# Cross-attention on one core: the row factors turned as whole 128x128 tiles, the mask tiles of a step made in one GpSimd instruction

## The chip, the cores and the metric

One NeuronCore of one Trainium2 chip runs the whole program. The metric is the device time of one execution in microseconds (us). The engines are TensorE (PE; PEld is its weight load), VectorE (DVE), ScalarE (ACT), GpSimd (POOL) and SyncE (SP, which issues DMAs). They run their own instruction streams in order and wait for each other with semaphores.

## The reference, cut to what matters

B = 8 batches, S = 512 tokens, D = 512, 16 heads of 32 columns. The change lies in the attention alone; all is float32.

```
q, k, v = split(LN(x) @ Wq.T + bq), split(ctx @ Wk.T + bk), split(ctx @ Wv.T + bv)
scores  = q @ k.T / sqrt(32)
scores  = where(mask == 0, -1e9, scores) + attn_bias     # mask [8,1,512,512], bias [1,16,512,512]
out     = softmax(scores) @ v
x       = x + out @ Wo.T + bo
x       = x + static_ffn(LN(x)) + routed_ffn(LN(x))      # untouched here
```

## The kernel before, in words

Three stages follow each other: `project` (q, k, v, a mask tensor `pos`, split feed-forward weights), `attend`, `blend` (output projection and feed-forward). Only `attend` changes.

**Steps and rounds.** One step of `attend` takes 128 queries of one batch against its 512 keys, for a group of four heads (`HG` = 4). 16 steps (`j`: four batches of four query tiles) make a round, two rounds a head group, eight rounds the stage: 128 steps. Two steps, an even and the odd one after it, are a pair, 256 queries; there are 64 pairs.

**What a step does.** GpSimd (L706) writes `pos - bias` into `t_s`, one 128x512 tile for each head. TensorE makes the scores of the four heads (L739) in `ps_s`, which has room for one step only. DVE (L829) reads `ps_s` and the GpSimd tile, writes their sum back over the tile and keeps its row minimum. ACT (L880) takes the exponential in place and sums the row into `total`. A step later TensorE turns the tiles (L750, four 128x128 transposes for each head), DVE (L836) and ACT (L867) copy the turned tiles out of PSUM to `pT`, and TensorE multiplies them with v (L764) into `ps_o`. `t_s` has four slots, so GpSimd may write step j only once the tiles of step j-4 are turned.

**Who makes which mask tile.** In the odd steps 1, 3, 5, 7, 9 and 11 of a round (`DVE_NBM`) GpSimd makes three tiles only. For the fourth, DVE subtracts the bias in `ps_s` itself (L814) and adds `pos` in its L829. These are called split steps here, and a pair with one a split pair: six of the eight pairs of a round, 48 in all. The other 16 pairs (steps 12 to 15) are plain.

**The row factors.** In an even step DVE inverts the eight row sums of the pair before (L849: 128x8). In the odd step after it TensorE spreads them over the heads' 32 rows (`spread`, L773): eight matmuls, for each head and query tile one with the reciprocal column, broadcast to 32 columns, as the stationary side against the identity. Each writes 32 rows of `ps_s`, bank 0, so it waits until DVE has read the first score tile of that step. ACT copies the result out (L886), and DVE multiplies it onto `ps_o` (L856).

**The order on the engines** is written out in the code. DVE, in a step: four L829, two copies L836, then in an even step L849 and L856. TensorE, in a step: scores, turns of heads 0 and 1, in an odd step `spread`, some L764, turns of heads 2 and 3, the rest of L764; the scores of a step wait until all four L829 of the step before are done. GpSimd also issues the loads of the next head group's bias (L693), one in each of the last four steps of every second round.

Of the kernel before, what the change touches and what calls it, by code (L numbers as in the profile page):

```python
# [17 lines left out]
P = 128  # L18
# [3 lines left out]
ALU = mybir.AluOpType  # L22
# [6 lines left out]
DK = D // H  # L29
# [495 lines left out]
def attend(nc, ident, bias, q_d, k_d, v_d, pos_d, att_d, x, wo_d, bo, rawU, rawV, kept, ahead):  # L525
# [13 lines left out]
    with ExitStack() as ctx:  # L539
        def sb(name, shape, dt=F32):  # L540
            return ctx.enter_context(nc.sbuf_tensor("a_" + name, shape, dt))
# [8 lines left out]
        t_s = sb("t_s", [P, NN, HG, S])  # L550
        nmax = sb("nmax", [P, NN, HG])
        pT = sb("pT", [P, 2, HG, NT, HALF])
        total = sb("total", [P, 2, 2, HG])
        rinv = sb("rinv", [P, 2, 2, HG])
        r_rows = sb("r_rows", [P, 2, HALF])
        y = sb("y", [P, 2, S])

# [51 lines left out]
        def nbm_by_dve(j, i):  # L609
            return i == HG - 1 and j in DVE_NBM  # L610
# [7 lines left out]
        def tiles(at):  # L618

            return HG * (QR * at[0] + at[1])  # L620
# [68 lines left out]
        @block.gpsimd  # L689
        def _(pool):  # L690
            def load_bias(hg, qt):
                rows = slice(qt * P, (qt + 1) * P)
                pool.dma_start(bias_rows(0, HG, qt), bias[0, hg * HG:(hg + 1) * HG, rows, :].rearrange("h p n -> p h n")) \  # L693
                    .then_inc(bias_in[qt], 16)

            def step(hg, g, j, half):
                b, qt = j // GQ, j % GQ
                if qt == 0:
                    pool.wait_ge(pos_in[b], 16 * g + 16)
                if half == 0 and b == 0:  # L700
                    wait_bias(pool, hg, qt)
                for i in range(HG):
                    if nbm_by_dve(j, i):
                        continue
                    pool.wait_ge(turned, tiles((g, j)) + i + 1)
                    pool.tensor_tensor(out=t_s[:, j % NN, i:i + 1, :], in0=pos_rows(b, qt, qt + 1), in1=bias_rows(i, i + 1, qt),  # L706
                                       op=ALU.subtract).then_inc(nbm_pool, 1)

            halves = B // NG
            for hg in range(NC):  # L710
                for half in range(halves):
                    g = hg * halves + half
                    for j in range(QR):
                        step(hg, g, j, half)
                        if hg < NC - 1 and half == halves - 1 and j >= QR - GQ:
                            pool.wait_ge(nbm_pool, count(lambda j, i: not nbm_by_dve(j, i), (g, j), HG - 1))
                            load_bias(hg + 1, j % GQ)
            pool.wait_ge(kept.x_in, 16)
            pool.wait_ge(kept.bo_in, 16)
            for t in range(NT):  # L720
                pool.tensor_tensor(out=kept.x1[:, 0, t, :], in0=kept.x1[:, 0, t, :], in1=kept.bo_r[:, :], op=ALU.add) \
                    .then_inc(kept.xb_done, 1)

        @block.tensor
        def _(pe):
            pe.sem_inc(turned, NN * HG)

            def step(g, j, more):
                if more:
                    b, qt = j // GQ, j % GQ  # L730
                    if qt == 0:
                        pe.wait_ge(qk_in[b], 32 * g + 32)
                    if at := lagged(g, j, 1):
                        pe.wait_ge(summed, tiles(at) + HG)
                    if at := half_end(g, j, 3):
                        pe.wait_ge(rows_kept, half(at) + 1)
                    for i in range(HG):
                        rows = slice(i * DK, (i + 1) * DK)
                        pe.matmul(ps_s[:, i, :], q[rows, b, qt * P:(qt + 1) * P], k[rows, b, :],  # L739
                                  start=True, stop=True).then_inc(scored, 1)  # L740
                def turn(at, i):
                    if i == 0:
                        need(pe, kept_act, 2 * quad(at))
                    elif i == 2:
                        pe.wait_ge(kept_act, 2 * quad(at) + 1)
                    else:
                        need(pe, kept_dve, 2 * quad(at) - 2 + (i + 1) // 2)
                    pe.wait_ge(exped, tiles(at) + i + 1)
                    for kt in range(NT):
                        last = pe.transpose(ps_t[:, BANK[i], kt * P:(kt + 1) * P],  # L750
                                            t_s[:, at[1] % NN, i, kt * P:(kt + 1) * P], ident[:, :])
                    last.then_inc(turned, 1)

                def weigh(at, kt):
                    b, h = at[1] // GQ, at[1] % GQ // 2
                    if kt == 0:
                        if h == 0:
                            pe.wait_ge(v_in[b], 16 * at[0] + 16)
                        need(pe, y_done, half(at))
                        pe.wait_ge(kept_dve, 2 * quad(at) + 2)  # L760
                        pe.wait_ge(kept_act, 2 * quad(at) + 2)
                    for i in range(HG):
                        rows = slice(i * DK, (i + 1) * DK)
                        last = pe.matmul(ps_o[rows, :], v[:, b, kt, rows],  # L764
                                         pT[:, h, i, kt, :], start=kt == 0, stop=kt == NT - 1)
                    last.then_inc(weighed, 1)

                def spread(at):
                    pe.wait_ge(inverted, half(at) + 1)
                    pe.wait_ge(summed, tiles((g, j)) + 1 if more else TR * ROUNDS)  # L770
                    for n in range(2):
                        for i in range(HG):
                            last = pe.matmul(ps_s[i * DK:(i + 1) * DK, 0, n * P:(n + 1) * P],  # L773
                                             rinv[:, at[1] // 2 % 2, n, i:i + 1].broadcast_to([P, DK]),
                                             ident[:, :], start=True, stop=True)
                    last.then_inc(rows_turned, 1)

                at = lagged(g, j, 1)
                if at:
                    turn(at, 0)  # L780
                    turn(at, 1)
                if ended := half_end(g, j, 2):
                    spread(ended)
                if older := half_end(g, j, 3):
                    weigh(older, 2)
                if at:
                    turn(at, 2)
                    turn(at, 3)
                if ended:
                    weigh(ended, 0)  # L790
                    weigh(ended, 1)
                if older:
                    weigh(older, 3)

            walk(pe, step, 3)
# [13 lines left out]
        def _(dve):  # L809
# [28 lines left out]
            def step(g, j, more):  # L838
                if more:
                    for i in range(HG):  # L840
                        row_min(g, j, i)
                if at := lagged(g, j, 1):
                    keep(at, 1)
                    keep(at, 3)
                if at := half_end(g, j, 1):
                    p = at[1] // 2 % 2
                    dve.wait_ge(exped, tiles(at) + HG)
                    need(dve, rows_turned, half(at) - 1)
                    dve.reciprocal(rinv[:, p, :, :], total[:, p, :, :]).then_inc(inverted, 1)  # L849
                if at := half_end(g, j, 3):  # L850
                    p, h = at[1] // GQ % 2, at[1] % GQ // 2
                    dve.wait_ge(weighed, NT * (half(at) + 1))
                    dve.wait_ge(rows_kept, half(at) + 1)
                    if h == 0:
                        dve.wait_ge(y_out[p], 16 * (NG // 2 * at[0] + at[1] // GQ // 2) + 16)
                    dve.tensor_tensor(out=y[:, p, h * HALF:(h + 1) * HALF], in0=ps_o[:, :], in1=r_rows[:, at[1] // 2 % 2, :],  # L856
                                      op=ALU.mult).then_inc(y_done, 1)
# [4 lines left out]
        def _(act):  # L862
# [6 lines left out]
            def step(g, j, more):  # L869
# [3 lines left out]
                for i in range(HG):  # L873
                    if i == 2 and at:
                        keep(at, 2)
                    if more:
                        act.wait_ge(summed, tiles((g, j)) + i + 1)
                        if j % 2 == 0 and i == 0:
                            need(act, inverted, half((g, j)) - 1)
                        act.activation(t_s[:, j % NN, i, :], t_s[:, j % NN, i, :], ACT.Exp, scale=-1.0,  # L880
                                       bias=nmax[:, j % NN, i:i + 1], accum_out=total[:, j // 2 % 2, j % 2, i:i + 1]) \
                            .then_inc(exped, 1)
                    if i == 0 and (ended := half_end(g, j, 2)):
                        act.wait_ge(rows_turned, half(ended) + 1)
# [711 lines left out]
```

## Time and profile before

| | |
|---|---|
| median of 3 runs | 1870.3 us (1870.19 to 1871.78) |
| the profiled execution, its own time | 1870.34 us |
| its span, first to last instruction | 1868.5 us |
| busy share of the span | PE 97%, DVE 56%, POOL 47%, ACT 43% |
| attention stage | from about 312 us to 914 us of the span |

Slices 8 to 19 of the page's 40 are the attention; there PE, DVE, POOL and ACT all stand at 8 or 9 tenths. After it PE alone is at 9. A busy PE is not a PE at its peak: ends of matmuls are modelled, and a wait shorter than that overlap is not seen as idle time. So the stage is read from the starts of instructions.

### The profile page before, as it was taken

Reading aid. Unit: us, or ns where it says so; the run is one execution under the profiler, and the core shown is the slowest. Engines: PE = TensorE matmul, PEld = TensorE weight load, DVE = VectorE, ACT = ScalarE, POOL = GpSimd, SP = SyncE. Lnnn points to the kernel's source line nnn. Section 1 sums busy time; section 2 is a strip of 40 time slices with the busy share of each in tenths; the row PEclk is TensorE's granted clock in tenths of the full one; section 3 lists DMA queues with packets and bytes.
Section 4 is the critical chain, followed back from the end, with each engine's and each line's share of the span. In section 5 each row is a group of like instructions: output and inputs, shape, how many; then the busy total and the mean of one; then the engine's idle time right before and its main releaser. Section 6 shows DMA issues by size and latency. Waiting matters only on the chain.

```text
span 1868.5 us, 31638 instructions
## 1 busy us (share of the span) xinstructions
PE 1817.4 (97%) x11736; PEld 1357.8 (73%) x11736; DVE 1044.4 (56%) x2431; ACT 797.2 (43%) x1750; POOL 876.1 (47%) x702
## 2 busy tenths in 40 slices
PE   6999998999999999999899999999999999999999
PEld 5888886555555555555587888888888888888887
DVE  5555554998999899899764423334233342333311
ACT  3222222888888888888522312213122121221210
POOL 1211113999999999999432132231322313223121
PEclk9999998999999999999999999999999999999999
DMA  8888888635434433541334453554535545355453
GB/s 295 296 295 311 313 312 305 246 128 181 137 112 173 144 117 131 187 136 47 105 136 141 167 193 118 193 185 169 192 116 193 186 169 192 115 191 187 149 187 130
DMA packets 198153, 340.12 MB, mean 182 GB/s; under 512 B 10609, under 2 KB 52209, under 8 KB 197489
## 3 DMA queue, kind: packets, MB, share of 16 engines
q1 hardware_dynamic: 194736, 325.50, 50.5%
q0 software_dynamic: 3264, 12.58, 1.9%
q8 instruction: 96, 1.57, 0.3%
q14 instruction: 57, 0.46, 0.1%
HBM read 268.84 MB, written 69.21 MB: 181 GB/s over the span
## 4 chain that ended last, share of the span: by engine, by line
PE 49%; DVE 1%; ACT 0%; issue 0%; DVEq 0%
PE n_ps_h L1493 18%; PE n_ps_y L1514 18%; PE n_ps_m L1417 9%; PE n_ps_y L1417 3%; PE n_ps_m L1411 1%; DVE k_x L1263 0%; DVE h_bias L1182 0%; DVE k_x L1118 0%; PE n_ps_y L1411 0%; PE n_ps_h L1466 0%; PE n_ps_h L1469 0%; DVE h_k L1191 0%; DVE n_stats L1121 0%; DVE h_q L1205 0%; ACT L1373 0%
## 5 line engine op out<-in xcount | busy, mean ns | idle before, releaser
L1090 POOL TENSOR_TENSOR n_g_l<-h_pos,n_g_h 128x512 fp32r<-128x512 f32 x128 | 175.3, 1370 | 609.4 <-DVE n_g_h L1271 609.4
L880 ACT ACTIVATE a_t_s<-a_t_s,a_nmax 128x512 f32<-128x512 f32 x512 | 364.3, 715 | 16.1 <-DVE a_nmax L829 15.9
L1493 PE MATMUL n_ps_h<-n_zT_h,n_w 128*128 128x512 f32 x1024 | 337.9, 391 | 0.0
L829 DVE CUSTOM_DVE_ANT_0 a_t_s<-a_ps_s,a_t_s 128x512 f32<-128x512 f32 x464 | 295.3, 687 | 45.8 <-PE a_ps_s L739 28.6
L750 PEld LDWEIGHTS a_ps_t<-ident,a_t_s 128*128 128x128 f32 x2048 | 221.2, 142 | 136.7 <-issue 108.8
L706 POOL TENSOR_TENSOR a_t_s<-a_pos,a_bias_t 128x512 f32<-128x512 f32 x256 | 317.8, 1271 | 0.2
L1514 PE MATMUL n_ps_y<-n_w,n_g_h 128*128 128x512 f32 x1024 | 316.6, 390 | 0.0
L1373 ACT ACTIVATE h_pos<-n_ps_h 128x512 f32<-128x512 f32 x128 | 75.5, 597 | 522.0 <-PE n_ps_h L1493 521.9
L750 PE MATMUL a_ps_t<-ident,a_t_s 128*128 128x128 f32 x2048 | 281.5, 281 | 0.3 <-ACT a_pT L867 0.3
L1271 DVE CAST n_g_h<-h_pos 128x512 fp32r<-128x512 f32 x128 | 54.4, 427 | 388.4 <-ACT h_pos L1373 388.4
L1493 PEld LDWEIGHTS n_ps_h<-n_zT_h,n_w 128*128 128x128 f32 x1024 | 192.9, 188 | 39.9
L1514 PEld LDWEIGHTS n_ps_y<-n_w,n_g_h 128*128 128x128 f32 x1024 | 191.2, 188 | 38.9
L1493 PE MATMUL n_ps_h<-n_zT_l,n_w 128*128 128x512 f32 x512 | 199.7, 390 | 0.0
L1514 PE MATMUL n_ps_y<-n_w,n_g_l 128*128 128x512 f32 x512 | 199.3, 389 | 0.0
L867 ACT ACTIVATE a_pT<-a_ps_t 128x512 f32<-128x512 f32 x256 | 151.6, 592 | 75.5 <-PE a_ps_t L750 75.4
L836 DVE COPY a_pT<-a_ps_t 128x512 f32<-128x512 f32 x256 | 164.3, 683 | 1.8 <-PE a_ps_t L750 1.8
L739 PE MATMUL a_ps_s<-h_k,h_q 32*128 32x512 f32 x1024 | 146.9, 643 | 17.8 <-DVE a_nmax L829 10.8
L764 PE MATMUL a_ps_o<-a_pT,a_v 128*32 128x256 f32 x2048 | 149.9, 388 | 0.0
L343 POOL TENSOR_TENSOR p_wf_l<-p_wf,p_wf_h 128x2048 fp32r<-128x2048 f32 x8 | 37.0, 4628 | 185.9 <-ACT p_wf_h L463 185.9
L706 POOL TENSOR_TENSOR a_t_s<-a_pos,h_bias 128x512 f32<-128x512 f32 x96 | 119.6, 1270 | 0.0
L1493 PEld LDWEIGHTS n_ps_h<-n_zT_l,n_w 128*128 128x128 f32 x512 | 96.6, 189 | 19.8
L1514 PEld LDWEIGHTS n_ps_y<-n_w,n_g_l 128*128 128x128 f32 x512 | 96.1, 188 | 20.1
(181 smaller groups left out, 2662.9 us busy)
## 6 DMA issues: line engine op xcount, KB each, us to landing
n_w<-wf_d SPq DMA_DIRECT2D x256, 512.0 KB, 4.0
a_pos<-pos_d SPq DMA_DIRECT2D x24, 1024.0 KB, 6.3
a_bias_t<-in_bias POOLq DMA_DIRECT2D x9, 1024.0 KB, 6.8
p_x_raw<-in_x SPq DMA_DIRECT2D x8, 1024.0 KB, 10.2
p_m_raw<-in_mask SPq DMA_DIRECT2D x8, 1024.0 KB, 12.8
k_d<-p_k_s SPq DMA_DIRECT2D x8, 1024.0 KB, 12.2
pos_d<-p_pos SPq DMA_DIRECT2D x8, 1024.0 KB, 10.5
v_d<-p_v_s SPq DMA_DIRECT2D x32, 256.0 KB, 5.3
```

The costliest lines, as they stand in the source:

```text
L706: pool.tensor_tensor(out=t_s[:, j % NN, i:i + 1, :], in0=pos_rows(b, qt, qt + 1), in1=bias_rows(i, i + 1, qt), op=ALU.subtract).then_inc(n ...
L739: pe.matmul(ps_s[:, i, :], q[rows, b, qt * P:(qt + 1) * P], k[rows, b, :], start=True, stop=True).then_inc(scored, 1)
L750: last = pe.transpose(ps_t[:, BANK[i], kt * P:(kt + 1) * P], t_s[:, at[1] % NN, i, kt * P:(kt + 1) * P], ident[:, :])
L764: last = pe.matmul(ps_o[rows, :], v[:, b, kt, rows], pT[:, h, i, kt, :], start=kt == 0, stop=kt == NT - 1)
L829: dve.tensor_tensor_reduce(t_s[:, j % NN, i:i + 1, :], ps_s[:, i:i + 1, :], added, 1.0, 3.0e38, ALU.add, ALU.min, nmax[:, j % NN, i:i + 1] ...
L836: dve.tensor_copy(dst, src).then_inc(kept_dve, 1)
L867: act.activation(dst, src, ACT.Copy).then_inc(kept_act, 1)
L880: act.activation(t_s[:, j % NN, i, :], t_s[:, j % NN, i, :], ACT.Exp, scale=-1.0, bias=nmax[:, j % NN, i:i + 1], accum_out=total[:, j // 2 ...
L1090: pool.tensor_tensor(out=g_l[:, f % NG, :], in0=g_f[:, f % NG, :], in1=g_h[:, f % NG, :].bitcast(F32), op=ALU.subtract).then_inc(g_low, 1)
L1417: last = pe.matmul(dst, stationary, moving, start=start and n == 0, stop=stop and n == len(passes) - 1)
L1493: last = pe.matmul(ps_h[:, f % 2, :], stationary, moving, start=i == 0, stop=i == len(passes) - 1)
L1514: last = pe.matmul(ps_y[:, t, :], gs[i], w2[:, f % NW, j, :], start=f == 0 and m == 0, stop=f == NF - 1 and m == 2)
```

## The change

`total` gets a last axis of one, and the reciprocals go into `r_cols`, where each stands 32 times side by side: one DVE reciprocal of 128x256 in place of 128x8. The tile of a query tile, 128 queries by 4 heads x 32 columns, is then turned by one 128x128 transpose, two for a pair, in place of eight 32-row matmuls. GpSimd makes the three or four tiles of a step in one instruction, with `pos` broadcast over the heads; it waits for the last of the tiles of step j-4, and its semaphore rises by three or four at once. The very first step of the stage keeps its four single instructions.

```diff
-        total = sb("total", [P, 2, 2, HG])
-        rinv = sb("rinv", [P, 2, 2, HG])
+        total = sb("total", [P, 2, 2, HG, 1])
+        r_cols = sb("r_cols", [P, 2, 2, HG, DK])
...
-                for i in range(HG):
-                    if nbm_by_dve(j, i):
-                        continue
-                    pool.wait_ge(turned, tiles((g, j)) + i + 1)
-                    pool.tensor_tensor(out=t_s[:, j % NN, i:i + 1, :], in0=pos_rows(b, qt, qt + 1), in1=bias_rows(i, i + 1, qt),
-                                       op=ALU.subtract).then_inc(nbm_pool, 1)
+                n = HG - nbm_by_dve(j, HG - 1)
+                for first, end in ((0, n),) if g + j else ((i, i + 1) for i in range(n)):
+                    pool.wait_ge(turned, tiles((g, j)) + end)
+                    pool.tensor_tensor(out=t_s[:, j % NN, first:end, :],
+                                       in0=pos_rows(b, qt, qt + 1).broadcast_to([P, end - first, S]),
+                                       in1=bias_rows(first, end, qt), op=ALU.subtract).then_inc(nbm_pool, end - first)
...
                     for n in range(2):
-                        for i in range(HG):
-                            last = pe.matmul(ps_s[i * DK:(i + 1) * DK, 0, n * P:(n + 1) * P],
-                                             rinv[:, at[1] // 2 % 2, n, i:i + 1].broadcast_to([P, DK]),
-                                             ident[:, :], start=True, stop=True)
+                        last = pe.transpose(ps_s[:, 0, n * P:(n + 1) * P],
+                                            r_cols[:, at[1] // 2 % 2, n, :, :].rearrange("p h k -> p (h k)"), ident[:, :])
...
-                    dve.reciprocal(rinv[:, p, :, :], total[:, p, :, :]).then_inc(inverted, 1)
+                    dve.reciprocal(r_cols[:, p, :, :, :], total[:, p, :, :, :].broadcast_to([P, 2, HG, DK])) \
+                        .then_inc(inverted, 1)
```

TensorE in an odd step, before: scores, turns of heads 0 and 1, the spread, turns of heads 2 and 3, the products with v.

```order
L739 MATMUL a_ps_s<-h_k,h_q 128x512 x4
L750 MATMUL a_ps_t<-ident,a_t_s 128x128 x8
L773 MATMUL a_ps_s<-ident,a_rinv 32x128 x8
L750 MATMUL a_ps_t<-ident,a_t_s 128x128 x8
L764 MATMUL a_ps_o<-a_pT,a_v 32x256 x8
```

The same place on TensorE in the changed kernel.

```order
L739 MATMUL a_ps_s<-h_k,h_q 128x512 x4
L750 MATMUL a_ps_t<-ident,a_t_s 128x128 x8
L772 MATMUL a_ps_s<-ident,a_r_cols 128x128 x2
L750 MATMUL a_ps_t<-ident,a_t_s 128x128 x8
L764 MATMUL a_ps_o<-a_pT,a_v 32x256 x8
```

Nothing moved; the eight narrow matmuls became two of the same shape as their neighbours.

DVE at the end of an even step, before: the two copies, the reciprocal, the multiplication onto `ps_o`, and the first row minimum of the odd step.

```order
L836 COPY a_pT<-a_ps_t 128x4x128 x2
L849 RECIPROCAL a_rinv<-a_total 128x8
L856 TENSOR_TENSOR a_y<-a_ps_o,a_r_rows 128x256
L829 ISA a_t_s,a_nmax<-a_ps_s,a_t_s 128x512
L829 ISA a_nmax 128x1
```

The same place on DVE in the changed kernel.

```order
L834 COPY a_pT<-a_ps_t 128x4x128 x2
L847 RECIPROCAL a_r_cols<-a_total 128x256
L855 TENSOR_TENSOR a_y<-a_ps_o,a_r_rows 128x256
L827 ISA a_t_s,a_nmax<-a_ps_s,a_t_s 128x512
L827 ISA a_nmax 128x1
```

The reciprocal keeps its place and has 256 columns where it had 8.

GpSimd at the end of a head group (steps 10 to 13 of its second round), before: tiles of single heads, and the first bias loads. `h_bias` is the bias tile of query tile 0, `a_bias_t` holds the others.

```order
L706 TENSOR_TENSOR a_t_s<-a_pos,a_bias_t 128x512 x10
L706 TENSOR_TENSOR a_t_s<-a_pos,h_bias 128x512 x4
L693 DMA h_bias<-in_bias 128x4x512
L706 TENSOR_TENSOR a_t_s<-a_pos,a_bias_t 128x512 x4
L693 DMA a_bias_t<-in_bias 128x4x512
```

The same place on GpSimd in the changed kernel.

```order
L705 TENSOR_TENSOR a_t_s<-a_pos,a_bias_t 128x2048
L705 TENSOR_TENSOR a_t_s<-a_pos,a_bias_t 128x1536
L705 TENSOR_TENSOR a_t_s<-a_pos,h_bias 128x2048
L693 DMA h_bias<-in_bias 128x4x512
L705 TENSOR_TENSOR a_t_s<-a_pos,a_bias_t 128x2048
L693 DMA a_bias_t<-in_bias 128x4x512
```

A step is one row now, and the loads stand behind the same steps as before.

## Rows read from the trace of the kernel before

**Rows 1.** Windows over the stage: us, busy us (instructions) by engine, clock, DMA.

```profile
316.00:912.00 596.00, 580.77 (x6112) 334.08 (x6116) 536.89 (x1453) 516.35 (x1342) 585.63 (x478) 0.99 0.42 144
```

**Rows 2.** Timeline, DVE, steps 70 and 71: start us, us, instruction, idle before.

```profile
641.97 0.69 DVE L829 CUSTOM_DVE_ANT_0 a_t_s<-a_ps_s,a_t_s 128x512 f32<-128x512 f32 x1 [0.19 <-PE a_ps_s L739]
...
644.42 1.28 DVE L836 COPY a_pT<-a_ps_t 128x512 f32<-128x512 f32 x2
645.62 0.19 DVE L849 RECIPROCAL a_rinv<-a_total 128x8 f32<-128x8 f32 x1
645.73 0.37 DVE L856 TENSOR_TENSOR a_y<-a_ps_o,a_r_rows 128x256 f32<-128x256 f32 x1
646.23 0.69 DVE L829 CUSTOM_DVE_ANT_0 a_t_s<-a_ps_s,a_t_s 128x512 f32<-128x512 f32 x1
...
649.05 0.69 DVE L829 CUSTOM_DVE_ANT_0 a_t_s<-a_ps_s,a_pos 128x512 f32<-128x512 f32 x1 [0.29 <-DVE a_ps_s L814]
...
651.16 0.69 DVE L829 CUSTOM_DVE_ANT_0 a_t_s<-a_ps_s,a_t_s 128x512 f32<-128x512 f32 x1 [0.21 <-PE a_ps_s L739]
```

**Rows 3.** Timeline, PE, the odd split step 71.

```profile
644.89 1.14 PE L739 MATMUL a_ps_s<-h_k,h_q 32*128 32x512 f32 x8
...
647.07 0.64 PE L773 MATMUL a_ps_s<-ident,a_rinv 128*32 128x128 f32 x16
647.64 1.09 PE L750 MATMUL a_ps_t<-ident,a_t_s 128*128 128x128 f32 x8
648.67 1.07 PE L764 MATMUL a_ps_o<-a_pT,a_v 128*32 128x256 f32 x16
649.85 1.14 PE L739 MATMUL a_ps_s<-h_k,h_q 32*128 32x512 f32 x8
```

**Rows 4.** Timeline, PE, the plain pair of steps 78 and 79.

```profile
677.29 1.14 PE L739 MATMUL a_ps_s<-h_k,h_q 32*128 32x512 f32 x8
...
685.32 1.07 PE L764 MATMUL a_ps_o<-a_pT,a_v 128*32 128x256 f32 x16
686.33 1.14 PE L739 MATMUL a_ps_s<-h_k,h_q 32*128 32x512 f32 x8
```

**Rows 5.** Timeline, DVE, first row minimum of steps 32 and 64.

```profile
464.12 0.69 DVE L829 CUSTOM_DVE_ANT_0 a_t_s<-a_ps_s,a_t_s 128x512 f32<-128x512 f32 x1 [0.47 <-POOL a_t_s L706]
...
612.54 0.69 DVE L829 CUSTOM_DVE_ANT_0 a_t_s<-a_ps_s,a_t_s 128x512 f32<-128x512 f32 x1 [0.85 <-PE a_ps_s L739]
```

**Rows 6.** Timeline, POOL, end of a head group.

```profile
591.68 0.77 POOL L693 DMA_DIRECT2D h_bias<-in_bias  x1 [0.30 <-POOL a_t_s L706]
...
610.70 4.99 POOL L706 TENSOR_TENSOR a_t_s<-h_pos,h_bias 128x512 f32<-128x512 f32 x4
```

**Rows 7.** Waits, 316 to 912 us: total us, times, longest.

```profile
DVE a_t_s L829 <- issue: 7.2, 17, 0.5
```

**Rows 8.** Groups by form: busy us, mean ns, idle before.

```profile
L849 DVE RECIPROCAL a_rinv<-a_total 128x8 f32<-128x8 f32 x64 | 12.3, 192 | 0.0
...
L1196 DVE RECIPROCAL n_coef<-n_coef 128x4 f32<-128x4 f32 x8 | 1.4, 178 | 0.3
```

**Rows 9.** Timeline, DVE, L856 alone and in front of a ready L829.

```profile
469.74 0.37 DVE L856 TENSOR_TENSOR a_y<-a_ps_o,a_r_rows 128x256 f32<-128x256 f32 x1
470.03 0.68 DVE L829 CUSTOM_DVE_ANT_0 a_t_s<-a_ps_s,a_t_s 128x512 f32<-128x512 f32 x1
...
913.68 0.42 DVE L856 TENSOR_TENSOR a_y<-a_ps_o,a_r_rows 128x256 f32<-128x256 f32 x1 [2.20 <-PE a_ps_o L764]
```

**Rows 10.** Timeline, ACT, the copy of turned head 0 in step 71.

```profile
646.65 0.60 ACT L867 ACTIVATE a_pT<-a_ps_t 128x512 f32<-128x512 f32 x1 [0.36 <-PE a_ps_t L750]
```

**Rows 11.** Groups of the page, GpSimd at 2048 columns in the first stage.

```profile
L343 POOL TENSOR_TENSOR p_wf_l<-p_wf,p_wf_h 128x2048 fp32r<-128x2048 f32 x8 | 37.0, 4628 | 185.9 <-ACT p_wf_h L463 185.9
```

**Rows 12.** Timeline, POOL, from step 2 on.

```profile
323.10 8.67 POOL L706 TENSOR_TENSOR a_t_s<-h_pos,a_bias_t 128x512 f32<-128x512 f32 x7 [0.56 <-DMA a_bias_t<-in_bias]
```

**Rows 13.** Timeline, DVE, first row minimum of step 2.

```profile
326.40 0.69 DVE L829 CUSTOM_DVE_ANT_0 a_t_s<-a_ps_s,a_t_s 128x512 f32<-128x512 f32 x1 [0.19 <-PE a_ps_s L739]
```

More of the change, by code:

```diff
@@ L880, in step @@
                         act.activation(t_s[:, j % NN, i, :], t_s[:, j % NN, i, :], ACT.Exp, scale=-1.0,
-                                       bias=nmax[:, j % NN, i:i + 1], accum_out=total[:, j // 2 % 2, j % 2, i:i + 1]) \
+                                       bias=nmax[:, j % NN, i:i + 1], accum_out=total[:, j // 2 % 2, j % 2, i, :]) \
                             .then_inc(exped, 1)
```

## The prediction

> **What bounds the kernel now.** I read the stage by its windows, then the timelines of one pair of steps on TensorE, DVE and ACT, and last the ends of the head groups. The windows show GpSimd busy for 585.63 of 596.00 us [rows 1], so at first sight it sets the pace. It does not, or only barely: away from the ends of head groups the pace comes from TensorE and DVE together.
>
> The split pair of steps 70 and 71 shows it. The first row minimum starts at 641.97 in the even step, at 646.23 in the odd one, at 651.16 in the next pair [rows 2]: 4.26 + 4.93 = 9.19 us. The even 4.26 is TensorE's, which issues its groups without a hole until the scores of step 71 at 644.89 [rows 3]; DVE starts on them 1.34 us later. The odd 4.93 is DVE's: its last row minimum of the step ends at 649.05 + 0.69, with the read of the minimum behind it, and the scores of step 72 follow at 649.85 [rows 2, 3]. TensorE waited there: its last products with v took 648.67 to 649.85, 1.18 us [rows 3], and the same products in a plain pair 1.01 us, 685.32 to 686.33 [rows 4]. So 0.17 us of TensorE in a split odd step are free already. In a plain pair nothing waits for DVE's own subtraction; scores to scores over the pair is 686.33 - 677.29 = 9.04 us [rows 4], all of it TensorE.
>
> GpSimd falls behind only where it issues bias loads. From the first row minimum of step 32 to that of step 64 are 148.42 us [rows 5]; twelve split and four plain pairs are 12 x 9.19 + 4 x 9.04 = 146.4. So about 2.0 us are lost per head group, at its end.
>
> **The change part by part.** Sums stand against the profiled execution's own 1870.34 us, 1.8 above its span; the median of the runs is 1870.3, so what is saved in the profile is taken off the median.
>
> *The spread on TensorE.* Spread to next turn takes 647.64 - 647.07 = 0.57 us [rows 3]. Eight transposes have their starts about 0.12 apart (1.09 us less the 0.28 that a single one is long, over seven gaps), so two cost 0.23. The gain in the step is at most 0.34, because the spread may not start earlier than now: DVE's first row minimum ends at 646.23 + 0.69, its read adds 0.08, and 647.07 lies 0.07 behind that [rows 2, 3]. The turn of head 2 then meets the next gate: ACT's copy of head 0 ends at 646.65 + 0.60 = 647.25 [rows 10], with a semaphore's 0.1 that is 647.35 in place of 647.64. I take 0.30.
> In a split odd step this is worth nothing: TensorE comes earlier to scores that wait for DVE, whose chain of 4.93 has no part in it. In a plain pair it is worth its 0.30.
>
> Here the Trainium skill speaks for more: TensorEngine Tiling (Array Packing), Key Properties, says that a change of the tiling mode drains TensorE. The page would let the whole 0.57 go but for the two transposes; the rows put DVE's minimum where the drain was, so the sum stays at 0.30.
>
> *The reciprocal on DVE.* 256 columns for 8. What does a further column cost? L856, 256 columns, takes 0.42 us when DVE was idle before it [rows 9], an L829 of 512 columns 0.69 [rows 2]: 0.27 / 256 = 1.05 ns a column in one pass. The trace has no long reciprocal. From above: 178 ns for 4 columns and 192 for 8 [rows 8] are 3.5 ns a column, if all of the difference is columns. From below: half a pass, 0.5 ns, as no instruction of the rows does better than one column in 1.05. I take one pass, for this reason: the two copies start 1.20 / 2 = 0.60 apart, that is 512 x 1.05 = 0.54 and a gap of 0.06. From the end of the second copy, 645.70, to the end of L856, 646.10 [rows 2], are 0.40 us for reciprocal and product together; two gaps and 256 columns are 0.12 + 0.27 = 0.39. Eight reciprocals fit in the remaining 0.01, not in eight times that. So the reciprocal grows by 248 x 1.05 = 0.26 us.
> What hides it: when the scores are there, an L829 starts 470.03 - 469.74 = 0.29 behind the start of L856 [rows 9]. In step 71 it started 646.23 - 645.73 = 0.50 behind it [rows 2]; so DVE waits 0.21 for TensorE, and 0.05 of the 0.26 are not hidden. DVE's even step becomes 4.31 in place of 4.26. Behind it everything is later by that: row minima, exponentials, next scores.
>
> *Pairs.* 48 split pairs: 9.19 + 0.05, together +2.4 us. 16 plain pairs: 9.04 - 0.30 + 0.05, together -4.0.
>
> *GpSimd.* Four tiles take 4.99 us now, 4.95 start to start [rows 6]. The nearest row with 2048 columns is 4628 ns [rows 11]; its output is another type, so I bound the four-head instruction by 4.4 and 4.95 and take 4.63; for three heads, three quarters of it, 3.5. A head group then asks of GpSimd 20 x 4.63 + 12 x 3.5 + four loads of 0.30 + 0.77 [rows 6] = 139 us; the pairs ask 12 x 9.24 + 4 x 8.79 = 146. So GpSimd keeps ahead, and the 2.0 us at the ends of three head groups go: -6.0 us; I take -5.7, as the waits that can be GpSimd's sum to 7.2 us over the stage [rows 7], start included.
> It waits for the last of four turned tiles now. The turns of step 70 end about 648.73 [rows 3]; the slot is wanted for step 74, whose first minimum comes near 651.16 + 9.19 = 660.35. That leaves 11.6 us for 4.63, a lead of up to 6.7. The four load steps take 4 x (4.63 + 1.07 - 4.40) = 5.2 of it, so there is no new wait, with 1.5 to spare.
> At the start there is no lead. Step 2 begins when its bias has landed, 323.10 [rows 12], and DVE took its first tile at 326.40 [rows 13]. As one instruction it ends at 327.73, so the row minima start 1.4 later; 0.3 of that comes back in step 3, where DVE waits for single tiles now. +1.1 us, once. The last pair's reciprocal stands in front of TensorE with nothing to hide it: +0.1.
>
> Sum: +2.4 - 4.0 - 5.7 + 1.1 + 0.1 = -6.1, so 1864.2 us. With half a pass a column the split pairs cost nothing and it is 1861; with GpSimd at its two bounds it is 1863 to 1868. The likeliest case's own range is 1860 to 1869.
>
> **The rivals.**
>
> *The reciprocal takes several passes (slower).* Place: DVE's even step, between the copies and the odd step's first row minimum. At 3.5 ns a column it grows by 0.87, of which 0.66 are not hidden in any of the 64 pairs: 64 x 0.66 - 16 x 0.30 - 4.5 = +33, 1903 us. It decides from 0.36 us of growth, 1.4 ns a column, where the sum passes zero. For it speaks that a reciprocal of 8 takes 14 ns longer than one of 4 [rows 8]; against it the 0.40 us above.
> At eight passes, 8.4 ns a column, growth is 2.08, 1.87 of it in the open: 64 x 1.87 - 9.3 = +110, 1980 us. The Trainium skill, VectorE: DVE Perf Modes, First, the fixed hardware budget, describes the reciprocal as an iterative divide with a repeat count of eight. If that means eight cycles a column this case holds; then eight columns would have taken 0.07, and the rows leave 0.01.
>
> *GpSimd gains nothing from the wide instruction (slower).* At 4.95 and 3.72 a head group asks 148 us of it, more than the pairs: GpSimd sets the pace as a whole, as now, and the pairs' gain is lost. At each end DVE finds four tiles at once rather than one in each 1.24 us: its last minimum starts 3 x 0.61 behind GpSimd instead of at once, some 1.7 us for three ends. With the start's 1.4 and little else, 1875. It decides from 4.9 us. Against it: [rows 11].
>
> *TensorE bounds every pair (faster).* Were DVE's 4.93 in split steps only the shadow of a late TensorE, each of 64 spreads would give up to 0.57 and the sum be -36 - 5: 1830. Against it: the 0.17 us of wait in [rows 3].
>
> **How the numbers follow.** Forecast 0.66; several passes up to 3.5 ns 0.10; eight passes 0.05; wide instruction no faster 0.10; TensorE everywhere 0.03; 0.06 for reciprocals between one pass and two, 1866 to 1880. A measurement of this kernel tells 0.2%, 3.7 us, from no change. Of the forecast 0.57 lies below 1866.6 and 0.09 within; with the last rival faster is 0.60. The case between gives 0.05 to the same, 0.14, and the rest, with 0.01 of it, is slower, 0.26. The range for 8 in 10 runs from 1857 to 1880: it holds the forecast, the GpSimd rival and the reciprocals between; the several passes, the eight and the fastest rival stay out, 0.18.
>
> **What would show it.** Right: the reciprocal near 0.45 us; the odd step's first minimum following L856 without a wait; TensorE's wait before the scores of split steps grown from 0.17 to about 0.5; plain pairs at 8.8, split pairs at 9.24; GpSimd with holes and no wait of DVE for it at steps 32, 64, 96; the blend as long as now. Wrong: a reciprocal over 0.55 us, a four-head instruction over 4.9, or split pairs below 9.1.

## The result: 3.9% slower, and the profile after

| | before | after |
|---|---|---|
| median, us (4 runs each) | 1870.24 (1870.11 to 1871.78) | 1944.22 (1943.3 to 1945.65) |
| ratio | | 1.0394 [1.0376, 1.0412] |
| span of the profiled execution, us | 1868.5 | 1943.1 |

The forecast was 1864.2 us with a range of 1857 to 1880. The time lies 64 us above the range, on the other side of no change.

The same view of the stage as in [rows 1], over its new length (windows: us, busy us by engine, clock, DMA share, GB/s):

```profile
316.00:986.00 670.00, 557.53 (x5206) 322.45 (x5206) 628.20 (x1452) 522.66 (x1343) 541.48 (x145) 0.99 0.38 128
```

The stage is longer although TensorE is busy 23 us less and GpSimd 44 us less. DVE is busy 91 us more, with as many instructions. The groups by form (busy us, mean ns, idle before) say which it is; the first line answers to [rows 8]:

```profile
L847 DVE RECIPROCAL a_r_cols<-a_total 128x256 f32<-128x256 f32 x64 | 111.5, 1743 | 0.0
...
L855 DVE TENSOR_TENSOR a_y<-a_ps_o,a_r_rows 128x256 f32<-128x256 f32 x64 | 23.3, 363 | 2.9 <-PE a_ps_o L764 2.9
```

The reciprocal takes 1743 ns where it took 192, so 64 of them are 99.2 us more. The product behind it, with as many columns, takes 363. Where this lands is seen in DVE's timeline of the same split pair, steps 70 and 71, as in [rows 2], and of a plain pair, steps 76 and 77; the plain pair before the change follows:

```profile
681.60 0.69 DVE L827 CUSTOM_DVE_ANT_0 a_t_s<-a_ps_s,a_t_s 128x512 f32<-128x512 f32 x1 [0.19 <-PE a_ps_s L739]
...
684.05 1.28 DVE L834 COPY a_pT<-a_ps_t 128x512 f32<-128x512 f32 x2
685.25 1.74 DVE L847 RECIPROCAL a_r_cols<-a_total 128x256 f32<-128x256 f32 x1
686.91 0.36 DVE L855 TENSOR_TENSOR a_y<-a_ps_o,a_r_rows 128x256 f32<-128x256 f32 x1
687.19 0.68 DVE L827 CUSTOM_DVE_ANT_0 a_t_s<-a_ps_s,a_t_s 128x512 f32<-128x512 f32 x1
...
692.11 0.69 DVE L827 CUSTOM_DVE_ANT_0 a_t_s<-a_ps_s,a_t_s 128x512 f32<-128x512 f32 x1 [0.21 <-PE a_ps_s L739]
...
718.70 0.68 DVE L827 CUSTOM_DVE_ANT_0 a_t_s<-a_ps_s,a_t_s 128x512 f32<-128x512 f32 x1
...
723.08 0.69 DVE L827 CUSTOM_DVE_ANT_0 a_t_s<-a_ps_s,a_t_s 128x512 f32<-128x512 f32 x1 [0.67 <-PE a_ps_s L739]
...
728.67 0.68 DVE L827 CUSTOM_DVE_ANT_0 a_t_s<-a_ps_s,a_t_s 128x512 f32<-128x512 f32 x1
```

```profile
669.55 0.69 DVE L829 CUSTOM_DVE_ANT_0 a_t_s<-a_ps_s,a_t_s 128x512 f32<-128x512 f32 x1 [0.21 <-PE a_ps_s L739]
...
673.84 0.69 DVE L829 CUSTOM_DVE_ANT_0 a_t_s<-a_ps_s,a_t_s 128x512 f32<-128x512 f32 x1 [0.15 <-POOL a_t_s L706]
...
678.62 0.69 DVE L829 CUSTOM_DVE_ANT_0 a_t_s<-a_ps_s,a_t_s 128x512 f32<-128x512 f32 x1 [1.05 <-PE a_ps_s L739]
```

First minimum to first minimum, the even step is 687.19 - 681.60 = 5.59 us (before 4.26) and the odd split step 4.92 (before 4.93). The plain odd step is 723.08 - 718.70 = 4.38 (before 4.78), the even one behind it 5.59 again. A split pair has become 10.51 for 9.19 us, a plain one 9.97 for 9.07.

TensorE in step 71, beside [rows 3]:

```profile
684.52 1.14 PE L739 MATMUL a_ps_s<-h_k,h_q 32*128 32x512 f32 x8
685.59 1.09 PE L750 MATMUL a_ps_t<-ident,a_t_s 128*128 128x128 f32 x8
688.02 0.41 PE L772 MATMUL a_ps_s<-ident,a_r_cols 128*128 128x128 f32 x2 [1.33 <-DVE a_nmax L827]
688.26 1.04 PE L750 MATMUL a_ps_t<-ident,a_t_s 128*128 128x128 f32 x8
```

The spread now costs TensorE 688.26 - 688.02 = 0.24 us (before 0.57), but TensorE stands still for 1.33 us in front of it. The scores of step 71 are out at 685.66; DVE comes to them only at 687.19, when the reciprocal and the product are done. The engine that was given less work waits for the engine that was given more.

On GpSimd the change did what it says. The groups that answer to [rows 11], and its timeline from the last load of a head group's end, the place of [rows 6], into the next group:

```profile
L705 POOL TENSOR_TENSOR a_t_s<-a_pos,a_bias_t 128x2048 f32<-128x2048 f32 x40 | 182.3, 4558 | 44.5 <-PE a_ps_t L750 44.3
...
L705 POOL TENSOR_TENSOR a_t_s<-a_pos,a_bias_t 128x1536 f32<-128x1536 f32 x32 | 110.5, 3453 | 7.2 <-PE a_ps_t L750 7.1
```

```profile
472.76 0.77 POOL L693 DMA_DIRECT2D a_bias_t<-in_bias  x1 [0.30 <-POOL a_t_s L705]
...
491.70 4.55 POOL L705 TENSOR_TENSOR a_t_s<-a_pos,h_bias 128x2048 f32<-128x2048 f32 x1 [2.00 <-PE a_ps_t L750]
496.44 3.46 POOL L705 TENSOR_TENSOR a_t_s<-a_pos,a_bias_t 128x1536 f32<-128x1536 f32 x1 [0.19 <-PE a_ps_t L750]
502.16 4.56 POOL L705 TENSOR_TENSOR a_t_s<-a_pos,a_bias_t 128x2048 f32<-128x2048 f32 x1 [2.26 <-PE a_ps_t L750]
```

Through the loads it does not wait for turned tiles, behind them it does again; in the whole stage it waits so before 95 of its 131 instructions. DVE's wait under the name that [rows 7] put at 7.2 us is nearly gone (waits: total us, times, longest):

```profile
DVE a_t_s L827 <- issue: 1.6, 3, 0.5
```

**Where the 74 us come from**, from the starts of the first minima of steps 0 to 126 in both traces: 47 split pairs x 1.31 = +61.6 and 15 plain pairs x 0.92 = +13.8; steps 0 and 1, 12.25 us before and 13.58 after, +1.3; the stalls at the ends of three head groups, 5.1 us in all, of which 0.3 stays, -4.8. The sum is +71.9, and the traces have 657.6 - 585.7 = 71.9. The time ahead of the stage is +0.5. The last pair, from the first minimum of step 126 to its last product, is +3.4, and the blend behind it -1.2; the blend's length differs by up to 3.8 us between the profiled executions, so this last part says nothing of the change. Together they are 74.6, the difference of the two spans.

### The profile page after: what moved, and what is told of

It is laid out like the page before. It is cut to its first block and busy times, and to the rows that moved or that the text cites. A ratio compares the mean times of both kernels' runs of the same rounds, so it can differ in the third digit from the quotient of the medians.

```text
span 1943.1 us, 29600 instructions
## 1 busy us (share of the span) xinstructions
PE 1795.5 (92%) x10840; PEld 1346.8 (69%) x10840; DVE 1135.4 (58%) x2431; ACT 803.3 (41%) x1750; POOL 831.5 (43%) x369
## 5 line engine op out<-in xcount | busy, mean ns | idle before, releaser
L705 POOL TENSOR_TENSOR a_t_s<-a_pos,a_bias_t 128x2048 f32<-128x2048 f32 (+1 forms) x72 | 292.7, 4066 | 51.7 <-PE a_ps_t L750 51.4
L834 DVE COPY a_pT<-a_ps_t 128x512 f32<-128x512 f32 x256 | 164.5, 684 | 2.1 <-PE a_ps_t L750 2.1
L705 POOL TENSOR_TENSOR a_t_s<-a_pos,h_bias 128x2048 f32<-128x2048 f32 x24 | 109.5, 4561 | 48.8 <-PE a_ps_t L750 48.8
L847 DVE RECIPROCAL a_r_cols<-a_total 128x256 f32<-128x256 f32 x64 | 111.5, 1743 | 0.0
```

The costliest lines, as they stand in the source:

```text
L705: pool.tensor_tensor(out=t_s[:, j % NN, first:end, :], in0=pos_rows(b, qt, qt + 1).broadcast_to([P, end - first, S]), in1=bias_rows(first, ...
L834: dve.tensor_copy(dst, src).then_inc(kept_dve, 1)
```

## The experiments

Theory: the reciprocal costs some 6 ns a column on DVE, 1.34 us of it uncovered in each pair; the two other parts do about what was forecast. Rival A: GpSimd's wide instruction slows DVE beside it. Rival B: the wait for the last of four tiles, or the turn of the whole tile on TensorE, delays the steps.

**e1: the changed kernel, GpSimd tile by tile again.**

```diff
-                n = HG - nbm_by_dve(j, HG - 1)
-                for first, end in ((0, n),) if g + j else ((i, i + 1) for i in range(n)):
...
+                for i in range(HG):
+                    if nbm_by_dve(j, i):
+                        continue
...
```

> Only the reciprocal of 256 columns and the two transposes; GpSimd makes its tiles one by one as before. Theory (a reciprocal costs about 6.2 ns a column, whatever runs beside it): L847 near 1743 ns again, even steps 5.59 us, odd steps 4.9 and 4.4, 1943 us. GpSimd has time enough in pairs of 10.5 us, so its single tiles cost nothing. Rival (the reciprocal is slowed by GpSimd's wide instructions beside it): L847 falls towards 450 ns and the time towards 1867 us.

Measured: 1943.88 us, 1.0401 [1.0387, 1.0416]. Groups by form, DVE:

```profile
L847 DVE RECIPROCAL a_r_cols<-a_total 128x256 f32<-128x256 f32 x64 | 111.5, 1743 | 0.0
```

The even step is 5.59 again. The whole loss is there without the wide instruction, and the reciprocal takes the same to a nanosecond beside another load on GpSimd. In the changed kernel itself 55 of the 64 reciprocals run beside a GpSimd instruction from start to end and two beside none, and all take 1740 to 1746 ns. Rival A and the first half of B fall. It also shows that GpSimd's gain is worth nothing here, as the longer pairs give it time anyway.

**e2: the kernel before with GpSimd's part of the change alone.** Reciprocal and spread are those of before.

```diff
-                for i in range(HG):
...
+                for first, end in ((0, n),) if g + j else ((i, i + 1) for i in range(n)):
...
```

> Only GpSimd's wide instruction; reciprocal and spread as before. Theory (the prediction's GpSimd term is right): the waits of DVE at steps 32, 64 and 96 go, 5.7 us saved, 1.1 lost at the start, split pairs 9.19, plain pairs 9.04 as before: 1865.7 us. Rival (a step's tiles come too late together): new waits of DVE for GpSimd, 1870 to 1875 us.

Measured: 1865.65 us, 0.9985 [0.9976, 0.9994]. DVE's timeline at steps 32 and 64, where [rows 5] show a wait for GpSimd or a late step:

```profile
465.30 0.69 DVE L829 CUSTOM_DVE_ANT_0 a_t_s<-a_ps_s,a_t_s 128x512 f32<-128x512 f32 x1 [1.05 <-PE a_ps_s L739]
...
611.82 0.69 DVE L829 CUSTOM_DVE_ANT_0 a_t_s<-a_ps_s,a_t_s 128x512 f32<-128x512 f32 x1 [1.05 <-PE a_ps_s L739]
```

The head group takes 146.52 us; the prediction asked 146.4 of one without stalls. What DVE waits for is TensorE. The stalls at the ends of the head groups are 4.9 us less, where 5.7 were forecast, and steps 0 and 1 are 1.5 longer: GpSimd's term was right in its place and nearly in its size.

**e7 and e8: the kernel before with a longer reciprocal.** The spread still reads one column of each head, so that TensorE does what it did; each reciprocal is written 8 times (64 columns) or 4 times (32).

```diff
...
-                                             rinv[:, at[1] // 2 % 2, n, i:i + 1].broadcast_to([P, DK]),
+                                             rinv[:, at[1] // 2 % 2, n, i, 0:1].broadcast_to([P, DK]),
...
-                    dve.reciprocal(rinv[:, p, :, :], total[:, p, :, :]).then_inc(inverted, 1)
+                    dve.reciprocal(rinv[:, p, :, :, :], total[:, p, :, :, :].broadcast_to([P, 2, HG, 8])).then_inc(inverted, 1)
...
```

> The kernel before, its reciprocal written 8 times side by side, 64 columns, of which the old spread reads one; GpSimd and TensorE as before. Theory (6.25 ns a column from the first one on, 0.21 us hidden): 542 ns, even steps 4.40, 0.14 x 64 = 9 us more in the pairs, of which the GpSimd stalls at the head groups' ends give back about 5: 1874 us. Rival (one pass, 1.05 ns a column, up to some width): 250 ns and 1869 us.

> As e7 with 32 columns. Theory: 342 ns, 0.15 us more than with 8, less than the 0.21 that DVE waits for TensorE in an even step, so even steps stay at 4.26 and the time at 1869 to 1870 us. Rival (nothing is hidden): 64 x 0.15 = 10 us more.

Measured: 64 columns 1871.56 us, 1.0015 [1.0005, 1.0024]; 32 columns 1869.53, 1.0002 [0.9993, 1.0012]. Groups by form, DVE, of e7 and of e8:

```profile
L849 DVE RECIPROCAL a_rinv<-a_total 128x64 f32<-128x64 f32 x64 | 34.7, 542 | 0.0
```

```profile
L849 DVE RECIPROCAL a_rinv<-a_total 128x32 f32<-128x32 f32 x64 | 21.9, 343 | 0.0
```

With 192 ns at 8 columns and 1743 at 256 there are four points: (343 - 192) / 24 = 6.3, (542 - 343) / 32 = 6.2, (1743 - 542) / 192 = 6.3 ns a column. It is a straight line of 142 ns + 6.25 a column from 8 columns on; the reciprocals of 4 columns in the last stage, 178 ns [rows 8], lie 11 ns above it. The 8 columns are read once each and the others repeated, with a stride of zero, and all lie on one line, so the repeated reading has no visible price. e8 adds 0.15 us to each even step and the step stays at 4.26; e7 adds 0.35 and it becomes 4.39, which is 0.13 more. So some 0.21 us are covered, as the prediction had it. e7 lost 2.2 us where its expectation reckoned 9 in the pairs less 5 at the ends of head groups. The ends gave back 4.3: the stall at step 96 is gone, and 0.6 and 0.3 us are left of those at 32 and 64. The pairs cost 6.6 and not 9: the even steps grew by 0.10 to 0.13 and not 0.14, and the odd steps became 0.01 to 0.02 shorter. Why is open.

**e4: short reciprocal, the 32 columns written by ACT.** ACT copies the eight reciprocals to 256 columns ahead of its copy of head 0; TensorE turns them as in the changed kernel; GpSimd has the wide instruction.

```diff
+                if ended := half_end(g, j, 2):
...
+                    act.wait_ge(inverted, 2 * half(ended) + 1)
...
+                    act.activation(r_cols[:, p, :, :, :], rinv[:, p, :, :, :].broadcast_to([P, 2, HG, DK]), ACT.Copy) \
+                        .then_inc(inverted, 1)
```

> As e3, but ACT spreads the 8 reciprocals to 256 columns, in its idle time ahead of the copy of head 0 in an odd step. Theory (DVE's even step was all that went wrong, the other terms stand): even steps 4.26, plain odd steps 4.45, split odd steps 4.93, no GpSimd stalls: 1861 us. Rival (ACT's copy delays the turned head 0, and the turn of head 2 behind it): plain odd steps stay at 4.7 or more, 1864 to 1868 us.

Measured: 1861.76 us, 0.9958 [0.9946, 0.9971]. Groups by form, ACT, and DVE's timeline of the plain pair of steps 76 and 77:

```profile
L873 ACT ACTIVATE a_r_cols<-a_rinv 128x256 f32<-128x256 f32 x64 | 25.9, 405 | 0.7 <-DVE a_rinv L848 0.7
```

```profile
664.79 0.69 DVE L828 CUSTOM_DVE_ANT_0 a_t_s<-a_ps_s,a_t_s 128x512 f32<-128x512 f32 x1 [0.21 <-PE a_ps_s L740]
...
669.08 0.69 DVE L828 CUSTOM_DVE_ANT_0 a_t_s<-a_ps_s,a_t_s 128x512 f32<-128x512 f32 x1 [0.15 <-PE a_ps_s L740]
...
673.52 0.69 DVE L828 CUSTOM_DVE_ANT_0 a_t_s<-a_ps_s,a_t_s 128x512 f32<-128x512 f32 x1 [0.70 <-PE a_ps_s L740]
```

Even 4.29, odd 4.44 where the kernel before had 4.78; the split odd steps stay at 4.93. In e2, with GpSimd's part alone, the plain odd steps keep their 4.78. So the turn of whole tiles is worth 0.34 us in a plain pair and nothing in a split one, and the second half of rival B falls too. With the work of widening taken from DVE, the change does what it was forecast to do.

**e3: short reciprocal, the 32 columns written by DVE.** As e4, with the copy behind the product L855 on DVE. **e5** is the same with GpSimd tile by tile.

```diff
...
+                if at := half_end(g, j, 1):
...
+                    dve.wait_ge(inverted, 2 * half(at) + 1)
+                    dve.tensor_copy(r_cols[:, p, :, :, :], rinv[:, p, :, :, :].broadcast_to([P, 2, HG, DK])).then_inc(inverted, 1)
```

> As the changed kernel, but the reciprocal has 8 columns and DVE spreads it with a copy of 256 columns behind L856, reading the same stride of zero and writing the same tile. Theory (the cost lies in the reciprocal's arithmetic): the copy takes 0.2 to 0.4 us, even steps 4.25 to 4.45, 1862 to 1870 us. Rival (the cost lies in reading with a stride of zero, or in writing 256 columns to SBUF beside GpSimd): the copy takes over 1.2 us, even steps over 5.2, over 1920 us.

Measured: 1993.99 us, 1.0669 [1.0654, 1.0683], slower than the changed kernel itself. The expectation failed. Groups by form, then the timelines of DVE and of GpSimd:

```profile
L860 DVE COPY a_r_cols<-a_rinv 128x256 f32<-128x256 f32 x64 | 136.2, 2128 | 0.0
```

```profile
692.27 1.68 DVE L860 COPY a_r_cols<-a_rinv 128x256 f32<-128x256 f32 x1
...
702.84 1.72 DVE L860 COPY a_r_cols<-a_rinv 128x256 f32<-128x256 f32 x1
```

```profile
690.34 3.46 POOL L706 TENSOR_TENSOR a_t_s<-a_pos,a_bias_t 128x1536 f32<-128x1536 f32 x1 [0.17 <-PE a_ps_t L751]
...
700.95 3.46 POOL L706 TENSOR_TENSOR a_t_s<-a_pos,a_bias_t 128x1536 f32<-128x1536 f32 x1 [0.25 <-PE a_ps_t L751]
```

GpSimd's instructions end at 693.80 and 704.41, DVE's copies at 693.95 and 704.56, 0.15 us behind each. Of the 64 copies 62 end 0.148 to 0.164 us after the end of a GpSimd instruction that ran when they began; the two that found GpSimd idle take 0.28 us. So neither the stride of zero nor the 256 columns make it slow by themselves; what is left of the expectation's rival is GpSimd beside it. If the copy waits for the running instruction, shorter instructions must shorten it, which is e5:

> As e3 (DVE copies the 8 reciprocals to 256 columns), but GpSimd makes its tiles one by one, 1.24 us each, in place of 3.4 to 4.6 us. Theory (the copy of e3 stood until GpSimd's running instruction ended, since 62 of its 64 copies ended 0.15 us behind one): a copy now waits for a short instruction only, 0.3 to 1.5 us, mean near 0.9, even steps about 4.9 and the time about 1905 us. Rival (the copy is slow by itself, by its stride of zero or its 256 columns): it keeps its mean of 2.1 us and the time its 1994 us.

Measured: 1901.9 us (2 runs), 1.0177 [1.0156, 1.0197]. Groups by form, then DVE's and GpSimd's timeline:

```profile
L860 DVE COPY a_r_cols<-a_rinv 128x256 f32<-128x256 f32 x64 | 53.1, 830 | 0.0
```

```profile
704.69 0.36 DVE L860 COPY a_r_cols<-a_rinv 128x256 f32<-128x256 f32 x1
```

```profile
702.37 12.56 POOL L707 TENSOR_TENSOR a_t_s<-h_pos,a_bias_t 128x512 f32<-128x512 f32 x10
```

Starts on GpSimd are 1.25 apart, so the second of the ten ends near 704.9, and the copy at 705.05. Again 62 of 64 copies end 0.15 behind a GpSimd instruction. Their mean has fallen from 2128 to 830 ns, yet single ones last up to 3.85 us: seven of the 64 let two to four instructions end on GpSimd. Why is open.

**e6: e4 with less on DVE.** With GpSimd given room, two of the six steps of a round in which DVE makes the last mask tile go to GpSimd, and the first three steps stay tile by tile.

```diff
-    DVE_NBM = (1, 3, 5, 7, 9, 11)
+    DVE_NBM = (1, 3, 9, 11)
...
-                for first, end in ((0, n),) if g + j else ((i, i + 1) for i in range(n)):
+                for first, end in ((0, n),) if g or j > 2 else ((i, i + 1) for i in range(n)):
```

> As e4 (ACT spreads the reciprocals), with the time that GpSimd gained put to use: split steps only 1, 3, 9 and 11 of a round in place of six, and GpSimd's first three steps tile by tile. Theory (a split pair is DVE's at 9.19 and a plain one TensorE's at 8.72, and GpSimd needs 140 of 143 us a head group): 16 pairs get 0.47 us shorter, 1 us less at the start, 1853 us. Rival (GpSimd then sets the pace): DVE waits for it at the ends of head groups, 1860 us or more.

Measured: 1851.04 us (1850.76 to 1851.99), 0.9906 [0.9891, 0.9920], the fastest of all: 0.9% below the kernel before. GpSimd's timeline:

```profile
626.72 4.55 POOL L706 TENSOR_TENSOR a_t_s<-a_pos,a_bias_t 128x2048 f32<-128x2048 f32 x1
631.24 4.57 POOL L706 TENSOR_TENSOR a_t_s<-a_pos,h_bias 128x2048 f32<-128x2048 f32 x1
635.78 11.41 POOL L706 TENSOR_TENSOR a_t_s<-a_pos,a_bias_t 128x1536 f32<-128x1536 f32 x3
```

It runs without a hole here, and DVE does not wait for it at steps 32 and 64. 16 pairs went from 9.19 to 8.72 us, 7.5 of the 10.7 that lie between e4 and e6; of the rest 0.8 are steps 0 and 1, where GpSimd makes single tiles again, and 1.6 lie ahead of the stage, where the programs are alike.

## Why the prediction was wrong, step by step

**The step that failed is *The reciprocal on DVE*: "Eight reciprocals fit in the remaining 0.01, not in eight times that", and from it "I take one pass".** The term was mis-sized: 0.26 us of growth forecast, 1743 - 192 = 1.55 measured, at 6.25 ns a column where 1.05 was taken. Less the 0.21 that are covered, 1.34 are in the open in each of 64 pairs (5.59 - 4.26 = 1.33 measured). The rival "the reciprocal takes several passes" had the place, the formula and the point from which it decides: with 1.55 it reads 64 x 1.34 - 4.8 - 4.5 = +76, and +74 was measured. It had 0.15 of the chance.

The reading went wrong in one gap. The 0.40 us between the end of the second copy and the end of L856 were filled with two gaps of 0.06 and 256 columns. But an instruction's end can be read for the reciprocal too. In [rows 2] it ends at 645.62 + 0.19 = 645.81, that is 0.11 behind the copies' end at 645.70; less one gap of 0.06 this leaves 0.05 us for eight columns, 6 ns each. From there to the end of L856, 646.10, are 0.29 for 0.27 of columns, so there is next to no gap behind a reciprocal. The missing gap of some 0.05 hid the eight columns' 0.05. e8 and e7 bear it out: from the copies' end to the reciprocal's are 0.26 us at 32 columns and 0.46 at 64, which is 0.06 + 6.25 ns a column again. In the changed kernel it is the same: 685.33 to 686.99 are 1.66 = 0.06 + 256 x 0.00625, and 0.28 to the end of L855 at 687.27. Two unknowns had one sum, and the rows had the second.

The upper bound of 3.5 ns, from 192 against 178 ns for 4 columns [rows 8], fell short too: four columns at 6.25 are 25 ns, and the row shows 14. The two reciprocals stand in different stages with different neighbours. A difference of 14 ns between them bounds nothing.

The prediction named the Trainium skill, VectorE: DVE Perf Modes, First, the fixed hardware budget, with its repeat count of eight for the reciprocal, and its weight against the trace rested on that sum. The four points above decide: a cost in every column, as an iterative divide would have it, but 6.25 ns, not the 8.4 that eight of this kernel's passes would be.

**What bounds the kernel: right.** e2 and e4 take GpSimd's lag away and the split pairs keep 4.26 + 4.93; e4 moves the plain pairs alone.

**The spread on TensorE: right.** Two transposes take 0.24 (0.23 forecast); a plain pair gains 0.34 in e4 (0.30), a split one nothing. The gate at ACT's copy of head 0, for which 0.04 was taken off, did not bind.

**GpSimd: right.** 4.56 us for four heads (4.63), 3.45 for three (3.5). Alone it brings 3.7 (e2), where its term and the start's were -5.7 + 1.1 = -4.6; its trace has -4.9 and +1.5. In the changed kernel it would not have been needed.

**The start: nearly right.** Steps 0 and 1 are 1.3 us longer (1.4 forecast); the 0.3 that step 3 was to give back did not come. **The tail: wrong by its size**, +0.1 forecast for a reciprocal that now takes 1.74 us with nothing to hide it. From the start of the last reciprocal to that of the last product L855 are 4.92 us for 2.69 before, 2.2 more. The forecast's own growth of 0.26, with nothing to hide it, was already more than its 0.1.

**The range.** Its upper end left out the case of 1903 us that the prediction's own upper bound gave. Even that would not have held 1944, since the bound itself was too low.

## What to carry to other kernels

Before an operation is widened from 8 to 256 columns, read its cost a column from ends: its own end less that of the instruction before it, not a sum over it and its neighbour. A cost a column that the trace shows only at eight columns has to be priced by its own row, however cheap the neighbours' columns are; where it is dear, compute few and let an engine with slack spread them (e4: ACT at 405 ns). A relief for TensorE paid by DVE is worth nothing where TensorE already waits for DVE.

## What the runs showed of the hardware

- A DVE reciprocal costs 6.25 ns a column (8 to 256 columns: before, e8, e7, after) beside 1.05 for the row minimum, the copy from PSUM and the product, and the instruction behind it ends with almost no gap: 0.01 to 0.02 us where 0.06 is usual.
- A DVE copy of 128x256 from SBUF to SBUF did not run beside a GpSimd instruction: 0.28 us with GpSimd idle, up to 4.00 with it busy, ending 0.15 behind GpSimd's (e3, e5). The Trainium skill, SBUF — State Buffer, Who interferes with whom, says that a DVE copy in a mode with two ports and a GpSimd instruction exclude each other, and that whichever is issued first holds the shared ports for its whole length. The trace of e3 agrees for a GpSimd instruction that came first; that a copy which came first holds GpSimd up, and that this copy ran in such a mode, no run shows, and the copies of e5 that let several GpSimd instructions end are not explained by it. The row minimum beside the same GpSimd instructions stays at 0.69 us, and the copies L834 and L835, which read PSUM, at 1.28 for two.
- ACT's copy of the same 256 columns takes 405 ns beside a busy GpSimd (e4).
